# Gate and up weights become the stationary operand, for pairs of 128-token slots

**Profiler page.** How to read it: one execution, slowest core, us unless ns; L and a number is a source line. 1 busy time by engine, 2 the same in 40 slices (tenths; PEclk the granted TensorE clock), 3 DMA queues, 4 the chain that set the end, 5 groups by cost and what they waited for, 6 DMA issues and landing times.

```text
span 1104.8 us, 25756 instructions
## 1 busy us (share of the span) xinstructions
PE 913.9 (83%) x7798; PEld 682.6 (62%) x7798; DVE 783.8 (71%) x3866; ACT 549.2 (50%) x1342; POOL 597.4 (54%) x742
## 2 busy tenths in 40 slices
PE   7736999999935888888888888888884389999996
PEld 7724888888713555565555555656552268888885
DVE  5595666666656788887888888888874855556553
ACT  5432334333312667776677666776663323334332
POOL 4045666666432556665655556656331566667662
PEclk9999999999955999999999999999996589999998
DMA  9074111111085334444343333444300611111110
GB/s 279 1 157 106 44 43 47 45 44 44 28 206 136 104 99 104 117 110 109 104 106 98 105 91 100 115 117 103 103 3 1 157 43 43 43 40 48 43 42 18
DMA packets 77867, 92.40 MB, mean 84 GB/s; under 512 B 9284, under 2 KB 68364, under 8 KB 72488
## 3 DMA queue, kind: packets, MB, share of 16 engines
q1 hardware_dynamic: 69160, 73.62, 25.7%
q0 software_dynamic: 8576, 17.13, 5.7%
HBM read 58.74 MB, written 30.08 MB: 80 GB/s over the span
## 4 chain that ended last, share of the span: by engine, by line
PE 54%; DVE 23%; ACT 10%; DMA 6%; issue 5%; POOL 1%; SPq 1%; POOLq 0%; ACTq 0%; DVEq 0%
PE bank L1416 11%; DVE bank L1183 10%; PE bank L1370 6%; PE bank L1372 6%; PE bank L1371 5%; PE bank L1381 5%; ACT prob L857 4%; DMA q_stack<-negmaxT 4%; PE bank L1440 3%; DVE k_stack L1064 3%; DVE maxs L1183 2%; PE bank L1502 2%; PE bank L1321 2%; PE bank L1486 2%; PE bank L1445 2%
## 5 line engine op out<-in xcount | busy, mean ns | idle before, releaser
L1183 DVE CUSTOM_DVE_ANT_0 bank<-bank,mask_qk 128x256 f32<-128x256 f32 (+1 forms) x1024 | 330.8, 388 | 81.0 <-PE bank L1465 76.0
L658 POOL TENSOR_SCALAR_AFFINE_SELECT prob<-prob 128x512 f32<-128x512 f32 x256 | 158.4, 635 | 201.5 <-ACT prob L857 201.3
L857 ACT ACTIVATE prob<-bank 128x512 f32<-128x512 f32 x384 | 219.2, 606 | 39.9 <-PE bank L1481 25.9
L1149 DVE SCALAR_TENSOR_TENSOR ffn_space<-ffn_space,prob,bank 128x256 f32<-128x256 f32 x268 | 116.9, 477 | 143.9 <-ACT ffn_space L766 140.9
L762 ACT COPY ffn_space<-bank 128x256 f32<-128x256 f32 x268 | 86.7, 376 | 247.4 <-PE bank L1381 247.4
L600 POOL DMA_INDIRECT prob<-token_rows,ids x134 | 137.9, 1029 | 47.4 <-issue 43.7
L1416 PE MATMUL bank<-down_s,ffn_space 128*128 x1072 | 151.5, 284 | 1.3 <-ACT ffn_space L762 1.3
L1416 PEld LDWEIGHTS bank<-down_s,ffn_space 128*128 128x128 f32 x1072 | 129.9, 191 | 24.3 <-issue 22.5
L1183 DVE DVE_READ_ACCUMULATOR2_ANT maxs<- 128x1 f32 x1024 | 142.1, 139 | 0.0
L1481 PE MATMUL bank<-q_stack,k_stack 98*128 98x256 bf16 x512 | 98.5, 274 | 11.8 <-DMA q_stack<-negmaxT 11.4
L1465 PE MATMUL bank<-k_stack,q_stack 96*128 96x256 bf16 x512 | 95.9, 280 | 11.8 <-DMA k_stack<-qk_parts 9.2
(11 more groups left out here) (179 smaller groups left out, 1831.5 us busy)
## 6 DMA issues: line engine op xcount, KB each, us to landing
q_stack<-qk_parts SPq DMA_DIRECT2D x32, 576.0 KB
k_stack<-qk_parts SPq DMA_DIRECT2D x96, 192.0 KB
qk_parts<-ffn_space SPq DMA_DIRECT2D x64, 192.0 KB, 2.3
token_rows<-rows SPq DMA_DIRECT2D x16, 528.0 KB, 8.5
rows<-x SPq DMA_DIRECT2D x8, 520.0 KB, 7.2
rows<-in_x SPq DMA_DIRECT2D x8, 512.0 KB, 7.2
prob<-token_rows,ids POOLq DMA_INDIRECT x134, 2.6
x<-norm_space,ids POOLq DMA_INDIRECT x67, 2.3
```

Source lines behind the costliest of these rows:

```text
L658: g.affine_select(out=some, in_=some, compare_op=ALU.is_ge, fill=0.0, base=0, pattern=[[0, 4], [1, P]], channel_multiplier=-1).then_inc(pr ...
L857: s_.activation(dst, src[:, :], ACT.Exp).then_inc(st_free, 1)
L1149: ins = v_.scalar_tensor_tensor(hid[:, w, h], silu[:, w, h], slot_rows[:, u, W0 + e:W0 + e + 1], UP[w][:, h], ALU.mult, ALU.mult)
L1183: ins = v_.tensor_tensor_reduce(src[:, j * keys:(j + 1) * keys], src[:, j * keys:(j + 1) * keys], mask_qk[:, 0:keys], 1.0, LEAST, ALU.add, ...
```

**Starting point.**

| what | value |
| --- | --- |
| median of three runs | 1110.02 us |
| profiled execution, its own time; its span | 1106.53 us; 1104.8 us |
| PE, DVE, ACT, POOL busy, share of the span | 83%, 71%, 50%, 54% |
| 140 to 300 us (first FFN): PE, DVE, ACT, POOL busy | 156.76, 105.43, 61.27, 102.42 us; granted clock 1.00 |
| second FFN: first gate product; last indices ready | 889.00 us; 882.25 us |
| second FFN: last gate product; last scatter issued | 1089.22 us; 1096.32 us |
| granted clock 870 to 890, 890 to 900 us | 0.50, 0.84 |
| starts of successive 512-column products | 1002.03 and 1002.27 us |
| DVE: 128x128 add from PSUM (L1156); scaled multiply of 256 columns from PSUM (L1149) | 280; 477 ns |
| DVE: statistics (L1115); their end (L1120) | 283; 180 ns |
| ACT: copy of 256 columns (L762); silu of 512 (L766) | 376; 616 ns |
| DVE, sort: one-hot of 512 bf16 columns beside one of 268 | 411 ns |
| POOL memset of the row buffers | 1.5 us |

**Task.**

```python
def ffn(x):                                      # x: 8192 tokens x 128
    macro = sigmoid(x @ macro_w)                 # 4 groups, the best one is taken
    micro = sigmoid(einsum('td,gde->tge', x, micro_w))   # 2 experts in each group, both are taken
    w = macro_full[:, :, None] * micro_full      # weights of the 2 experts of one group
    gate = silu(einsum('td,edf->tef', x, gate_w))        # f = 256
    up = einsum('td,edf->tef', x, up_w)
    return einsum('te,tef,efd->td', w, gate * up, down_w)

x = x + 0.5 * ffn(layernorm(x))
x = x + attention(layernorm(x))                  # 16 heads of 8 channels, chunk mask
x = x + 0.5 * ffn(layernorm(x))
```

**Modification.** A slot pair of 256 tokens takes the place of a slot, and groups are padded to 256 tokens: 35 pairs, 70 slots. The gate and up weights of the pair's group are copied first to fixed buffers (high gate and both up parts by ScalarE, low gate by VectorE), and are then the stationary operand, in pieces of 128x128; the transposed tokens, 256 columns, move. The result comes out transposed, so it is the stationary operand of the down products as it is: the transposes and copies of the hidden values are gone. Since tokens now lie along the columns there, the expert weights are applied to the down results, one expert after the other (`add_expert`). ScalarE does the normalization, two pairs ahead, and the high half. Gathers run ten slots ahead in place of eight. In the sort, GpSimd's product with the tile numbers is done on VectorE. The buffers change places, the attention's zeros for the stacks come from another buffer, and ones_of_values now clears the buffer of the values too and runs on GpSimd after the first splits of the attention.

In most of these hunks the removed lines, which are printed above, are left out.

```diff
@@ -29,11 +29,11 @@
 EF = EXPERTS * 256
 FCH = EF // P
 NLOG = GROUPS + GROUPS * EXPERTS
-SLOTS = (TOK + GROUPS * (P - 1)) // P
+PAIR = 2 * P
+SLOT_PAIRS = (TOK + GROUPS * (PAIR - 1)) // PAIR
+SLOTS = 2 * SLOT_PAIRS
 RING = 12
-AHEAD = 8
-HEAD = SLOTS % RING
-FIRST_W = (RING - HEAD) % 2
+AHEAD = 10
 ROW = C + 4
 MEAN, RSTD, W0 = C, C + 1, C + 2
 XROW = C + 2
...
@@ -89,10 +94,8 @@
         scale_s = sb("scale_s", [P, 1])
         bqs_s = sb("bqs_s", [P, 1])
         bo_s = sb("bo_s", [P, C])
-        gate_hi = sb("gate_hi", [P, GROUPS * EF], F32R)
-        gate_lo = sb("gate_lo", [P, GROUPS * EF], F32R)
-        up_hi = sb("up_hi", [P, GROUPS * EF], F32R)
-        up_lo = sb("up_lo", [P, GROUPS * EF], F32R)
+        gate_s = sb("gate_s", [P, 2, GROUPS * EF], F32R)
+        up_s = sb("up_s", [P, 2, GROUPS * EF], F32R)
         down_s = sb("down_s", [P, GROUPS * EF])


...
@@ -132,14 +135,13 @@
         xnT = norm_space[:, 1024:2048].rearrange("p (w t) -> p w t", w=2)


-        sn = xn[:, 0, 0:2, :]
-        slot_out = norm_space[:, 2 * C:2 * C + RING * XROW].rearrange("p (u c) -> p u c", c=XROW)
-        snT_hi = sb("snT_hi", [P, 2, P], F32R)
-        snT_lo = sb("snT_lo", [P, 2, P], F32R)
+        slot_out = norm_space[:, 0:RING * XROW].rearrange("p (u c) -> p u c", c=XROW)
+        snT_hi = sb("snT_hi", [P, 2, PAIR], F32R)
+        snT_lo = sb("snT_lo", [P, 2, PAIR], F32R)
+        up_ring1 = also("up_ring1", [P, 6, 512], F32R)
         ffn_space = sb("ffn_space", [P, 6 * 512])
         silu = ffn_space[:, 0:2 * EF].rearrange("p (w f) -> p w f", w=2)
         hid = ffn_space[:, 2 * EF:4 * EF].rearrange("p (w f) -> p w f", w=2)
-        hidT = ffn_space[:, 4 * EF:6 * EF].rearrange("p (w f) -> p w f", w=2)


         qf = ffn_space[:, 0:512]
...
@@ -149,11 +151,13 @@
+        gate_ring = also("gate_ring", [P, 2, 2, EF], F32R)
+        up_ring0 = also("up_ring0", [P, 2, EF], F32R)
...
@@ -163,6 +167,8 @@
+        sn = pv_s[:, :, :].rearrange("p w (k c) -> p w k c", c=C)
+        up_ring = [up_ring0, up_ring1[:, 4:6, :]]
...
@@ -258,7 +266,7 @@
-        SNT, GATE, UP, HT, Y = bank[0], bank[1:3], bank[3:5], bank[5:7], bank[7]
+        SNT, GATE, UP, Y = bank[0:2], bank[2:4], bank[4:6], bank[6:8]
...
@@ -545,11 +532,11 @@
             def fill_sources(q):
                 pool.wait_ge(r_xn[1], q)
                 step(g.memset(att[KMAX:KROWS, :, :, :], TWO_BF16_ONES))
+                step(g.memset(xn2[64:KMAX, :, :], 0.0))
+                pool.sem_inc(fill_ready, 1)
+
+            def ones_of_values():
                 step(g.memset(v_aug[:, :, :, :], 0.0))
-                pool.sem_inc(fill_ready, 1)
-
-            def ones_of_values():
-                pool.wait_ge(stacks_ready, 16 * N_FILLS)
                 for g4 in range(HEADS // BANDS):
                     k = g4 % 3
                     step(g.memset(v_aug[:, :, BANDS * g4:BANDS * (g4 + 1), 9 * k + 8:9 * k + 9], 1.0))
...
@@ -576,52 +563,31 @@
                     if i == 2:
                         fill_sources(2 * i + 2)
             def ffn(r):
+                def fetch(s):
+                    u = s % RING
                     if s < SLOTS:
+                        wait(pool, f_scat[u], 16 * loads(r, s))
                         g.indirect_dma_start(slot_rows[:, u, :], None, row_dram[r][:, :],
                                              bass.IndirectOffsetOnAxis(ap=ids[:, s:s + 1], axis=0),
                                              bounds_check=TOK - 1, oob_is_err=False).then_inc(f_load[u], 16)
+                pool.wait_ge(weights_lo, 1)
+                wait(pool, pv_done, 4 * BATCH * r)
+                step(g.memset(slot_rows[:, :, :], 0.0))
+                pool.wait_ge(inv_ids, r + 1)
+                pool.wait_ge(rows_out, 16 * 8 * (r + 1))
+                for s in range(AHEAD):
+                    fetch(s)
+                for s in range(SLOTS):
+                    u = s % RING
                     pool.wait_ge(f_out, r * SLOTS + s + 1)
                     g.indirect_dma_start(FFN_DST[r][:, :], bass.IndirectOffsetOnAxis(ap=ids[:, s:s + 1], axis=0),
                                          slot_out[:, u, 0:FFN_COLS[r]], None, bounds_check=TOK - 1,
                                          oob_is_err=False).then_inc(f_scat[u], 16)
+                    fetch(s + AHEAD)
             def add_bias(n):
                 pool.wait_ge(ln1_done, n + 1)
@@ -666,6 +632,7 @@
                 split_rest(q_part, 1, 0, q_split)
                 split_k_first(1)
                 split_rest(k_part, 1, 3, k_split)
+                ones_of_values()
                 def iteration(i, v):
                     b, n, u, r, has = stages(i, v)
...
@@ -750,22 +714,59 @@
+                first_n = r * SLOT_PAIRS
+                def norm(j):
+                    wait(act, f_snT, first_n + j - 1)
+                    for k in range(2):
+                        s = 2 * j + k
+                        u = s % RING
+                        act.wait_ge(f_load[u], 16 * (loads(r, s) + 1))
+                        row = slot_rows[:, u, :]
+                        ins = s_.activation(sn[:, j % 2, k, :], row[:, 0:C], ACT.Identity, bias=row[:, MEAN:MEAN + 1],
+                                            scale=row[:, RSTD:RSTD + 1])
+                    ins.then_inc(f_sn, 1)
+                def high_half(j):
+                    n = first_n + j
+                    act.wait_ge(f_snT, n + 1)
+                    wait(act, f_up, 2 * (n - 1))
+                    s_.copy(snT_hi[:, j % 2, :], SNT[j % 2][:, 0:PAIR]).then_inc(f_hi, 1)
+                def copy_gate_high(j, start):
+                    wait(act, f_gate, 2 * (first_n + j - 1))
+                    s_.copy(gate_ring[:, j % 2, 0, :], gate_s[:, 0, bass.ds(start, EF)]).then_inc(f_ghc, 1)
+                def copy_up(j, start):
+                    wait(act, f_up, 2 * (first_n + j - 1))
+                    s_.copy(up_ring[j % 2][:, :, :], up_s[:, :, bass.ds(start, EF)]).then_inc(f_upc, 1)
+                def activate(j, e):
+                    n = first_n + j
+                    act.wait_ge(f_gate, 2 * n + e + 1)
+                    wait(act, f_h, 2 * (n - 1) + e + 1)
+                    s_.activation(silu[:, e, :], GATE[e][:, :], ACT.Silu).then_inc(f_silu, 1)
+                act.wait_ge(rt_pos, r + 1)
+                act.wait_ge(weights_lo, 2)
+                start = group_column(act, 0)
+                copy_gate_high(0, start)
+                copy_up(0, start)
+                norm(0)
+                norm(1)
+                high_half(0)
+                for j in range(SLOT_PAIRS):
+                    if j + 1 < SLOT_PAIRS:
+                        high_half(j + 1)
+                    activate(j, 0)
+                    if j + 2 < SLOT_PAIRS:
+                        norm(j + 2)
+                    if j + 1 < SLOT_PAIRS:
+                        start = group_column(act, j + 1)
+                        copy_gate_high(j + 1, start)
+                    activate(j, 1)
+                    if j + 1 < SLOT_PAIRS:
+                        copy_up(j + 1, start)
@@ -789,6 +790,7 @@
+                act.wait_ge(ones_ready, 1)
...
@@ -1026,6 +1028,8 @@
                 step(v_.scalar_tensor_tensor(r_a[:, :], sig[:, 0, :], 0.5, r_a[:, :], ALU.mult, ALU.mult))
                 for e in range(EXPERTS):
                     step(v_.tensor_tensor(rows[:, :, W0 + e], sig[:, 1 + e, :], r_a[:, :], ALU.mult))
+                step(v_.scalar_tensor_tensor(rows[:, :, MEAN], rows[:, :, MEAN], -1.0, rows[:, :, RSTD], ALU.mult,
+                                             ALU.mult))
                 dve.sem_inc(rt_rows, 1)

                 dve.wait_ge(rt_rank, r + 1)
@@ -1037,9 +1041,9 @@
                 step(v_.tensor_tensor(place[:, :, :], cum[:, :, :], total, ALU.subtract))
                 step(v_.tensor_tensor(place[:, :, :], place[:, :, :], rank, ALU.add))

-                step(v_.tensor_scalar(cnt_i[:, :], cum[:, :, NT - 1:NT].rearrange("p g t -> p (g t)"), float(P - 1), None,
+                step(v_.tensor_scalar(cnt_i[:, :], cum[:, :, NT - 1:NT].rearrange("p g t -> p (g t)"), float(PAIR - 1), None,
                                       ALU.add))
-                step(v_.tensor_scalar(cnt_i[:, :], cnt_i[:, :], 7, 7, ALU.logical_shift_right, ALU.logical_shift_left))
+                step(v_.tensor_scalar(cnt_i[:, :], cnt_i[:, :], 8, 8, ALU.logical_shift_right, ALU.logical_shift_left))
                 step(v_.tensor_copy(padded[:, :], cnt_i[:, :]))
                 step(v_.tensor_tensor_scan(base[:, :], ones64[:, 0:GROUPS], padded[:, :], 0.0, ALU.mult, ALU.add))
                 step(v_.tensor_tensor(base[:, :], base[:, :], padded[:, :], ALU.subtract))
@@ -1064,6 +1068,10 @@
                         v_.tensor_tensor(hot_[:, w, :, :], iota[:, 0:width, :],
                                          where_[:, bass.ds(INV * step_, INV)].unsqueeze(1).to_broadcast(
```

(180 more changed lines are left out.)

116 lines of the change are left out of this document (11 added, 105 removed).

**After the run.** Change in run time: -4.1%.

The changed kernel takes 1065.22 us (median of four runs, 1062.77 to 1066.83) against 1109.67 us before: a ratio of 0.9592, 95% interval 0.9567 to 0.9616, so 44 us less. The profiled execution took 1065.42 us, its span 1063.7 us (before 1106.53 and 1104.8). The profiled execution before was 3 us faster than its median, so the two spans differ by 41 us and not by 44.

What follows compares the result with a forecast made beforehand. The prediction took TensorE to pace the old FFNs, GpSimd likely to end last in the new ones, and VectorE to be the sort's busy engine. Savings of 9 to 10 us per FFN and 2 us per sort, about 23 us, gave 1087 us, range 1076 to 1101.

Steps and rivals of the forecast that it cites:

- The FFN's time before: Both FFNs before the change: TensorE sets the pace, 67 slots of 2.92 us make 195.6 us.
- The pace of a pair: FFNs after the change: TensorE needs 5.24 us a pair, GpSimd 5.32 us, so GpSimd likely ends last.
- TensorE's own term: FFN pair: 3.12 us gate and up, 1.78 down, 0.24 input transposes, 0.1 waits, together 5.24 us.
- the 0.1 us of waits: FFN pair on TensorE: an allowance for waits, 0.1 us of the 5.24 us.
- The gain of the pairs themselves: Each FFN: 12 us less on TensorE, reduced by GpSimd and a longer start to some 9 to 10 us.
- The fear of a costly exchange: FFN products of 256 columns: stationary exchange not hidden, 0.18 us each, 6.4 us a pair, kernel 1145 us; slower 0.06.
- The sort: Both sorts: with the product on VectorE a step takes 1.0 us instead of 1.13, saving 2 us per sort.
- VectorE's load: First FFN after the change: VectorE has about 4.8 us of work a pair, which leaves little slack.

**Why the prediction was right in direction and wrong in size.**

The prediction was 1087 us, faster, with a range from 1076 us; the measured time is 1065.22 us. The reasons one by one:

- **The FFN's time before.** This step failed. The prediction took TensorE's time in an FFN as 67 slots of 2.92 us, 195.6 us, from a single undisturbed slot. From first gate product to last down product the first FFN took 207 us. In every ring of twelve slots one slot had its hidden transposes ahead of its gate product, so that TensorE waited there for VectorE, and read its weight column (the place of its group's weights) twice more: intervals of 2.74 and 4.55 us where the others are 2.91, five times in each FFN. With the order and the reads of that slot made like those of all others the kernel before took 1095.66 us instead of 1108.62 us (same chip, ratio 0.9894), and the 207 us became 199; which of the two costs more was not tried apart. The other 4 us over 195.6 are the FFN's start and end. The change throws this loop out and with it the break, which nothing in its description says. In the traces this is 14.8 us of the two FFNs' gain, and the prediction had nothing for it.
- **The pace of a pair.** The prediction had 5.24 us for TensorE and 5.32 us for GpSimd, and said that GpSimd would likely end last. The mean is 5.24 and 5.20 us, and GpSimd does set it, at 1.32 to 1.33 us for nearly every gather or scatter. With half of the second FFN's scatters left out, TensorE ran that FFN's pairs at 4.87 us. So TensorE's own term was 0.37 us too high: products of 256 columns start 0.12 us apart, not 0.13, and in pairs of 4.87 us the 0.1 us of waits is not there. That the mean came out at the 5.24 us of TensorE's sum is luck. This did not show in the time, as GpSimd covers it. The Trainium skill, "TensorE: Matmul & The Clock Gate", section "Back-to-back issue gap", lists 262 cycles for an isolated product of 256 columns, 0.109 us at 2.4 GHz by estimate; the 0.12 us here includes a new stationary operand for each product.
- **The gain of the pairs themselves.** The prediction had 9 to 10 us an FFN, some 19 us in both. Against the kernel before with the ring's break mended and the sort's product moved (1087.0 us, FFNs of 210.31 and 207.87 us from indices to last scatter), the changed kernel's FFNs take 199.55 and 194.08 us: 24.6 us in both together. The removed transposes carry it: eight of them put back for each pair brought nearly every pair to 5.73 us and the kernel to 1104.05 us. In that kernel the two FFNs are 37.9 us longer than in the changed one, so the gain is these 37.9 us less 13.3 us that the pairs cost otherwise; the 13.3 us, three more padded slots among them, were not taken apart.
- **The fear of a costly exchange.** The prediction's strongest rival was that each new stationary operand shows at 256 columns: 0.18 us a product, 6.4 us a pair, 1145 us. It did not come: the products start 0.12 us apart. Its sum is wrong too: 35 pairs of 6.4 us are 224 us, 28 us over 195.6 in each FFN, which gives some 1165 us and not 1145.
- **The sort.** The mechanism was right, the size too small: 2 us a sort were foreseen, 3.9 us measured. The prediction added the durations of two VectorE operations to 1.13 us a step where their starts are 0.98 us apart, since neighbours overlap; with three operations a step is 0.77 us and not 1.0. In the kernel before, a one-hot of 268 elements took 0.72 us beside GpSimd's product of the same size, and 0.29 us for 280 elements without it, while the one of 512 elements, which started 0.15 us ahead of GpSimd's product (70.45 against 70.60 us), took 0.41 us both times. The Trainium skill, "SBUF — State Buffer", section "Who interferes with whom", says that a VectorE instruction with two SBUF inputs contends with a GpSimd instruction that reads SBUF, and calls the lock on the ports that they share exclusive; the trace agrees that they contend, 0.72 us against 0.29 us. Moved alone, the product brought the kernel before from 1108.62 to 1101.5 us.
- **Given back.** The attention was 4.8 us longer in the profiled execution after. Its code is as before but for clearings on GpSimd, and the granted clock dipped in stretches where it had been 1.00 before. Together with 1.1 us at two other places it gives back 6.0 us of a gain of 47.1. Most of it cannot be put on the change: from the last scatter of the first FFN to the second sort's first one-hot the kernel before took 559.7 us and the changed one 564.6, but the kernel before with the break mended and the sort's product moved, whose attention is that of the kernel before, took 564.2 us. In four profiles with the old attention this stretch took 559.7 to 564.2 us, in four with the new one 562.5 to 565.3. The cause of the dips is open.
- **VectorE's load.** The prediction added up 4.8 us a pair in the first FFN and feared little slack. The copy of the low weights took 0.45 us on average and not 0.68, and pairs of 4.87 us occur in that FFN, so VectorE does not set the pace.

The main cause of the measured outcome is the FFNs, 39.4 us of it in the profiled executions: 24.6 us because TensorE no longer transposes the hidden values, net of what the pairs cost, and 14.8 us because the old loop's break at each ring is gone; the sorts add 7.7 us. About 23 us of these 47.1 had been foreseen; the break is the largest part of the rest, with 5.6 us more from the pairs and 3.7 us more from the sorts.

Windows of the attention (length, busy time of PE, PEld, DVE, ACT and POOL, granted clock, DMA share, GB/s), first of the kernel before, then of the kernel after:

```profile
370.00:400.00 30.00, 25.96 (x301) 17.45 (x300) 24.90 (x156) 20.18 (x48) 18.01 (x25) 1.00 0.41 105
...
427.00:477.00 50.00, 43.61 (x518) 29.45 (x517) 42.52 (x268) 35.06 (x85) 27.64 (x40) 1.00 0.36 98
```

```profile
347.00:377.00 30.00, 26.02 (x274) 18.05 (x278) 23.83 (x145) 20.56 (x48) 16.39 (x23) 0.94 0.40 107
...
427.00:477.00 50.00, 43.32 (x474) 29.01 (x472) 41.33 (x259) 34.30 (x81) 31.50 (x44) 0.97 0.40 109
```

The granted clock is 1.00 before, 0.94 and 0.97 after. The whole stretch from last scatter to first one-hot, first of the kernel before, then of the kernel before with the break mended and the sort's product moved:

```profile
304.16:863.83 559.67, 446.87 (x4930) 294.29 (x4930) 444.44 (x2652) 346.14 (x822) 282.72 (x397) 0.93 0.39 103
```

```profile
291.67:855.91 564.24, 452.38 (x4930) 300.26 (x4930) 445.47 (x2653) 346.09 (x822) 284.42 (x398) 0.92 0.39 102
```

**What to carry to other kernels.**

Do not multiply one clean period by the count: divide the whole stage by the count as well, and where the two differ (207 us over 67 slots is 3.09 us, not 2.92, of which start and end explain 0.05) list the intervals and find the odd ones, as a rewrite removes them or keeps them whatever it was meant for. When TensorE loses work, ask which engine is next: here GpSimd, with 1.33 us for each indirect transfer, takes back some 0.34 us of each pair. When the unit of work doubles, count the prefetch distance in the new unit along the whole ring of waits: with gathers eight slots ahead instead of ten the same kernel took 1145.84 us.

**What the hardware showed that was not expected.**

VectorE did three operations a step in 0.77 us where two took 0.98 us with GpSimd beside it: an operation moved onto the busier engine made that engine faster. A clearing of GpSimd's, which reads nothing, also stood beside a VectorE operation of 0.73 us that takes 0.20 us without it. A new stationary float32r operand of 128x128 for every 256 columns costs TensorE next to nothing at the full clock: the starts are 0.12 us apart, of which 0.107 us are the columns at 2.4 GHz.
